# LayerNorm 1 of a retention and mixture-of-experts layer: folded into centred weights and scaled evictions instead of normalized and transposed tiles

### What does this kernel compute?

```python
def _layernorm(x, axis=-1, eps=1e-05):
    m = jnp.mean(x, axis=axis, keepdims=True)
    v = jnp.var(x, axis=axis, keepdims=True)
    return (x - m) / jnp.sqrt(v + eps)

def _L0_attn_ref(x, Wq, Wk, Wv, Wg, Wo, g_norm_w):       # x: 2 x 1024 x 128, 4 heads, dk 32, dv 64
    q, k = _apply_rotary((x @ Wq.T), (x @ Wk.T))         # reshaped to heads
    v = x @ Wv.T
    scores = jnp.einsum('bhtd,bhsd->bhts', q * dk ** -0.5, k) * decay_mask[None]
    o = jnp.einsum('bhts,bhsd->bhtd', scores, v)
    rms = jax.lax.rsqrt(jnp.mean(o * o, axis=-1, keepdims=True) + EPS)
    g = x @ Wg.T
    return ((o * rms * g_norm_w) * (g * jax.nn.sigmoid(g))) @ Wo.T

x = x + _L0_attn_ref(_layernorm(x), Wq, Wk, Wv, Wg, Wo, g_norm_w)
x = x + _L0_ffn_ref(_layernorm(x), ...)   # 8 experts, top 2, and a shared expert, hidden 128
```

### What does the change do?

The reading of x for attention no longer goes through LayerNorm. The mean is taken out of the weights: on TensorE each of three parts of the weights is multiplied by the matrix I - 1/128 (CEN), and the result is split. x is loaded a second time, laid out by features (xt, arranged on the host, held in the buffer CB until the experts need it), and split as it is. The factor 1/sqrt(var + eps) is applied where results leave PSUM: to the gates by ScalarE's scale, and to the values as its square (once for v, once for k of the same token). The factor of q cancels in the root-mean-square norm, and the norm's epsilon, in a column of SQ, is multiplied by var + eps to make up for it. The low parts of x are now made by GpSimd, the first q and k projection is one unsplit float32 product, and the weights and the first x come as whole blocks of 128 KB.

```diff
+        XT = CB[:, 0:GROUPS, :].rearrange("r g n -> r (g n)")
+        WF = YM[:, 0:QK]
...
+        def early(g, p):
+
+            return p if g == 0 else g + 1
+
+        def early_tiles(j):
+            return slice(2 * j, 2 * j + 2) if j < 2 else slice((j - 1) * TILES, j * TILES)
+
+        def early_cols(j):
+            t = early_tiles(j)
+            return slice(t.start * P, t.stop * P)
+
+        def ring_cols(j):
+            return (slice(0, 2 * P), slice(2 * P, 4 * P), slice(0, GC), slice(0, GC), slice(0, GC))[j]
+
+        W_PART = (slice(0, QK), slice(QK, QK + HV), slice(QK + HV, QK + 2 * HV))
...
-        def load_first_x(eng, b):
-            eng.dma_start(X[:, b * P:(b + 1) * P], x[b, 0:P, :]).then_inc(ld_x[0].sem, 16)
+        def load_xt(eng, j):
+            c = early_cols(j)
+            dst = XT[:, c].rearrange("r (n k) -> r n k", k=2 * P)
+            eng.dma_start(dst, xt[c.start // (2 * P):c.stop // (2 * P)].rearrange("n r k -> r n k")).then_inc(ld_xt[j].sem, 16)
...
-            load_first_x(sp, 0)
+            load_xt(sp, 0)
+            load_x(sp, 0)
+            load_xt(sp, 1)
+            load_rotary(0)
             load_x(sp, 1)
-            load_rotary(0)
+            load_rotary(1)
+            load_xt(sp, 2)
             load_x(sp, 2)
-            load_rotary(1)
             load_x(sp, 3)
             sp.dma_start(CN[:, :], const).then_inc(ld_c.sem, 16)
             load_rotary(2)
             load_rotary(3)
+            load_xt(sp, 3)
             sp.dma_start(WO[:, :, :], wot).then_inc(ld_wo.sem, 16)
             sp.dma_start(GN[:, :], gnw).then_inc(ld_gn.sem, 16)
             sp.dma_start(GW[:, :], gatew).then_inc(ld_gw.sem, 16)
             sp.dma_start(UW[:, :], upw).then_inc(ld_up.sem, 16)
+            load_xt(sp, 4)
...
+            pool.memset(CEN[:, :], -1.0 / P).then_inc(cen_fill.sem, 1)
+            pool.wait_ge(cen_fill.sem, 1)
+            pool.affine_select(out=CEN[:, :], in_=CEN[:, :], compare_op=ALU.not_equal, fill=1.0 - 1.0 / P, base=0,
+                               pattern=[[-1, P]], channel_multiplier=1).then_inc(cen.sem, 1)
...
+            def rstd1(j):
+                t = early_tiles(j)
+                n = t.stop - t.start
+                pool.wait_ge(mv1.sem, t.stop // 2)
                 pool.tensor_scalar(VE1[:, t], MV1[:, t, 1], EPS, None, ALU.add).then_inc(ve1.sem, 1)
-                pool.wait_ge(ve1.sem, ve1.at(g, p))
-                pool.tensor_tensor(RS1[:, t], VE1[:, t], NHALF[:, 0:2], ALU.pow).then_inc(rs1.sem, 1)
+                pool.wait_ge(ve1.sem, ve1.at(j))
+                pool.tensor_tensor(RS1[:, t], VE1[:, t], NHALF[:, 0:n], ALU.pow).then_inc(rs1.sem, 1)
+                pool.wait_ge(rs1.sem, rs1.at(j))
+                pool.tensor_tensor(RV1[:, t], RS1[:, t], RS1[:, t], ALU.mult).then_inc(rv1.sem, 1)
+
+            def square_eps(g, p):
+
+                pool.wait_ge(ve1.sem, ve1.at(early(g, p)))
+                if g:
+                    pool.wait_ge(ss.sem, ss.at(g - 1, p))
+                pool.tensor_scalar(SQ[:, p, :, :, DV], VE1[:, tiles(g, p)].unsqueeze(1).to_broadcast([P, H, 2]), DV * EPS, None,
+                                   ALU.mult).then_inc(sq_eps.sem, 1)
+
+            def low_x(j):
+                c = ring_cols(j)
+                r = 0 if j < 2 else (j - 1) % 2
+                pool.wait_ge(xh1.sem, xh1.at(j))
+                pool.tensor_tensor(XL1[:, r, c], XT[:, early_cols(j)], XH1[:, r, c].bitcast(F32), ALU.subtract).then_inc(xl1.sem, 1)
...
-            rstd1(1, 1)
+            low_x(0)
+            low_x(1)
+            rstd1(0)
+            rstd1(1)
+            square_eps(0, 0)
+            square_eps(0, 1)
+            low_x(2)
+            rstd1(2)
             fold_norm()
             low_experts()
-            rstd1(2, 0)
-            rstd1(2, 1)
             rms(0, 0)
             normalize_out(0, 0)
-            rstd1(3, 0)
-            rstd1(3, 1)
+            low_x(3)
+            square_eps(1, 0)
+            rstd1(3)
             rms(0, 1)
             normalize_out(0, 1)
+            square_eps(1, 1)
+            rstd1(4)
+            low_x(4)
...
-            load_first_x(act, 1)
-            act.dma_start(W[:, 0:QK], wqkvg[:, 0:QK]).then_inc(ld_w[0].sem, 16)
-            act.dma_start(W[:, QK:], wqkvg[:, QK:]).then_inc(ld_w[1].sem, 16)
+            for i in (0, 2, 1):
+                act.dma_start(W[:, W_PART[i]], wqkvg[i]).then_inc(ld_w[i].sem, 16)
...
-            def x1_norm(g, p):
-                act.wait_ge(nm1.sem, pair(g, p) - max(NORM1, FOLD) + 1)
-                for b in range(2):
-                    t = g * TILES + 2 * p + b
-                    last = act.activation(XN1[:, g % 2, (2 * p + b) * P:(2 * p + b + 1) * P], X[:, t * P:(t + 1) * P],
-                                          ACT.Identity, bias=NM1[:, t:t + 1], scale=RS1[:, t:t + 1])
-                last.then_inc(xn1.sem, 1)
-
-            def x1_hi(g, p):
-                act.wait_ge(t1.sem, t1.at(g, p))
-                act.copy(XH1[:, g % 2, two(p)], place("x1_t", g, p)[:, 0:2 * P]).then_inc(xh1.sem, 1)
+            def x1_hi(j):
+                act.wait_ge(ld_xt[j].sem, 16)
+                if j > 2:
+                    for done in (qk, g_ps, v_ps):
+                        act.wait_ge(done.sem, done.at(j - 3, 1))
+                act.copy(XH1[:, 0 if j < 2 else (j - 1) % 2, ring_cols(j)], XT[:, early_cols(j)]).then_inc(xh1.sem, 1)
 
             def values(g, p):
                 act.wait_ge(v_ps.sem, v_ps.at(g, p))
-                if pair(g, p) < FOLD:
-                    act.wait_ge(rs1.sem, rs1.at(g, p))
-                    for b in range(2):
-                        last = act.activation(V[:, slot(g, p), b], place("proj_v", g, p)[:, b * HV:(b + 1) * HV], ACT.Identity,
-                                              scale=RS1[:, 2 * pair(g, p) + b:2 * pair(g, p) + b + 1])
-                else:
-                    last = act.copy(V[:, slot(g, p)].rearrange("r b n -> r (b n)"), place("proj_v", g, p))
+                act.wait_ge(rv1.sem, rv1.at(early(g, p)))
+                for b in range(2):
+                    last = act.activation(V[:, slot(g, p), b], place("proj_v", g, p)[:, b * HV:(b + 1) * HV], ACT.Identity,
+                                          scale=RV1[:, 2 * pair(g, p) + b:2 * pair(g, p) + b + 1])
                 last.then_inc(v_sb.sem, 1)
...
-                if pair(g, p) < FOLD:
-                    act.wait_ge(rs1.sem, rs1.at(g, p))
-                    for b in range(2):
-                        last = act.activation(SG[:, slot(g, p), b], place("proj_g", g, p)[:, b * HV:(b + 1) * HV], ACT.Silu,
-                                              scale=RS1[:, 2 * pair(g, p) + b:2 * pair(g, p) + b + 1])
-                else:
-                    last = act.activation(SG[:, slot(g, p)].rearrange("r b n -> r (b n)"), place("proj_g", g, p), ACT.Silu)
+                act.wait_ge(rs1.sem, rs1.at(early(g, p)))
+                for b in range(2):
+                    last = act.activation(SG[:, slot(g, p), b], place("proj_g", g, p)[:, b * HV:(b + 1) * HV], ACT.Silu,
+                                          scale=RS1[:, 2 * pair(g, p) + b:2 * pair(g, p) + b + 1])
                 last.then_inc(sg.sem, 1)
...
             def split_w(i):
-                c = slice(0, QK) if i == 0 else slice(QK, QK + 2 * HV)
-                act.wait_ge(ld_w[i].sem, 16)
-                act.copy(WH[:, c], W[:, c]).then_inc(w_hi.sem, 1)
+                src = bA[:, i, 0:QK] if i else WF
+                act.wait_ge((w_ps[i] if i else w_full).sem, 1)
+                act.copy(WH[:, W_PART[i]], src).then_inc(w_hi[i].sem, 1)
...
+            x1_hi(0)
             split_w(0)
-            x1_hi(0, 0)
+            split_w(2)
+            x1_hi(1)
             split_w(1)
-            x1_hi(0, 1)
             gates(0, 0)
             gates(0, 1)
-            x1_norm(1, 0)
             values(0, 0)
             values(0, 1)
             qk_sb(0, 0)
-            x1_hi(1, 0)
+            x1_hi(2)
             split_experts()
-            x1_norm(1, 1)
             values(1, 0)
             split_biases()
-            x1_hi(1, 1)
             qk_sb(0, 1)
             squares(0, 0)
             gates(1, 0)
             values(1, 1)
             qk_sb(1, 0)
-            x1_norm(2, 0)
-            x1_norm(2, 1)
             gates(1, 1)
-            x1_hi(2, 0)
+            x1_hi(3)
             transposed_out(0, 0)
             squares(0, 1)
-            x1_hi(2, 1)
             qk_sb(1, 1)
-            x1_norm(3, 0)
             gates(2, 0)
             gates(2, 1)
+            x1_hi(4)
             squares(1, 0)
...
             def stats1(g, p):
                 n = pair(g, p)
-                dve.wait_ge(ld_x[n].sem, 16 if n else 32)
+                dve.wait_ge(ld_x[n].sem, 16)
...
-            def x1_bias(g, p):
-                t = tiles(g, p)
-                dve.wait_ge(rs1.sem, rs1.at(g, p))
```

(189 more changed lines are left out.)

15 lines of the change are left out of this document (removed), and 4 rows, old and new, of the table PLACE.

### What did one profiled run look like?

The page is one execution under the profiler, slowest core; times in us unless marked ns, Lnnn a source line. Parts: engine busy times, 40 slices in busy tenths (PEclk is TensorE's granted clock), DMA queues, the critical chain, the costliest instruction groups (busy, mean ns, idle before and its releaser), DMA issues.

```text
span 134.0 us, 3604 instructions
## 1 busy us (share of the span) xinstructions
PE 128.3 (96%) x1359; PEld 101.3 (76%) x1359; DVE 104.5 (78%) x335; ACT 71.0 (53%) x138; POOL 45.0 (34%) x64
## 2 busy tenths in 40 slices
PE   5989999999999999999999999999999999999991
PEld 5977888989889886797686668866566656789991
DVE  3889999999989989839989942999646444498783
ACT  3459978546665248743462676227637444445240
POOL 6624599381847021609331350840020000000000
PEclk9999999999999999999999999999999999999999
DMA  3999900000000000284000004940069300000022
GB/s 96 309 371 326 346 26 5 0 5 2 5 0 5 0 5 0 92 361 188 0 0 5 0 5 152 393 165 0 5 199 397 116 0 0 0 0 0 0 86 78
DMA packets 8661, 12.53 MB, mean 94 GB/s; under 512 B 1298, under 2 KB 5676, under 8 KB 8644
## 3 DMA queue, kind: packets, MB, share of 16 engines
q1 hardware_dynamic: 7940, 11.71, 25.2%
q10 hardware_dynamic: 704, 0.59, 1.5%
HBM read 11.20 MB, written 1.10 MB: 92 GB/s over the span
## 4 chain that ended last, share of the span: by engine, by line
PE 86%; DVE 4%; DMA 4%; ACT 2%; issue 2%; ACTq 1%; DVEq 0%
PE bY L1294 18%; PE bU L1118 10%; PE bU L1119 8%; PE bU L1120 8%; PE bA L1194 6%; PE bA L1267 5%; PE bA L1162 4%; PE bU L1213 4%; DMA W<-wqkvg 4%; PE bU L1204 2%; PE bA L1188 2%; PE bU L1154 2%; PE bM L1239 1%; PE bM L1213 1%; PE bM L1233 1%
## 5 line engine op out<-in xcount | busy, mean ns | idle before, releaser
L517 ACT ACTIVATE HB<-bU,UB 128x512 f32<-128x512 f32 x36 | 24.7, 687 | 29.3 <-PE bU L1120 28.5
L1294 PE MATMUL bY<-HG,DW 128*128 128x512 f32 x48 | 24.6, 594 | 0.0
L1118 PE MATMUL bU<-XH,UWH 128*128 128x512 f32 x36 | 22.9, 635 | 0.0
L906 DVE TENSOR_TENSOR HG<-CB,HB 128x512 f32<-128x512 f32 x24 | 15.8, 684 | 5.8 <-ACT HB L517 4.2
L363 POOL TENSOR_TENSOR RR<-SS,NHALF 128x8 f32<-128x8 f32 x8 | 13.1, 1641 | 18.5 <-DVE SS L794 18.5
L1119 PE MATMUL bU<-XL,UWH 128*128 128x512 f32 x36 | 14.2, 395 | 0.0
L1120 PE MATMUL bU<-XH,UWL 128*128 128x512 f32 x36 | 14.2, 394 | 0.0
L775 DVE TENSOR_TENSOR SC<-bA,MASK 128x512 f32<-128x512 f32 x16 | 10.2, 678 | 1.9 <-PE bA L1162 1.9
L377 POOL TENSOR_SCALAR VE<-MV 128x2 f32<-128x2 f32 x8 | 2.4, 303 | 25.2 <-DVE MV L819 25.2
L1118 PE MATMUL bU<-WH,XH 128*128 128x256 f32 x34 | 10.5, 308 | 0.1
L1118 PEld LDWEIGHTS bU<-XH,UWH 128*128 128x128 f32 x36 | 6.8, 189 | 4.6 <-issue 4.1
(11 more groups left out here) (177 smaller groups left out, 303.5 us busy)
## 6 DMA issues: line engine op xcount, KB each, us to landing
CB<-scratch SPq DMA_DIRECT2D x12, 512.0 KB, 5.7
ROT<-rotary_tables SPq DMA_DIRECT2D x8, 256.0 KB, 4.7
X<-x SPq DMA_DIRECT2D x7, 128.0 KB, 5.0
out<-OUT SPq DMA_DIRECT2D x7, 128.0 KB, 3.0
UW<-upw SPq DMA_DIRECT2D x1, 576.0 KB, 5.3
DW<-dnw SPq DMA_DIRECT2D x1, 576.0 KB, 4.4
W<-wqkvg ACTq DMA_DIRECT2D x1, 256.0 KB, 4.7
W<-wqkvg ACTq DMA_DIRECT2D x1, 128.0 KB, 2.9
```

Of the source, the lines that this page charges most:

```text
L517: act.activation(HB[:, k, :], bU[(g * (E + 1) + k) % 2][:, :], ACT.Silu, bias=UB[:, e:e + 1]).then_inc(hid.sem, 1)
L906: dve.tensor_tensor(HG[:, k % RING, :], CB[:, k - 1, :], HB[:, k, :], ALU.mult).then_inc(gated.sem, 1)
L1118: pe.matmul(out_, ah, bh, start=start, stop=False)
L1294: pe.matmul(bY[:, :], DW[:, e * P:(e + 1) * P], HB[:, 0, :] if k == 0 else HG[:, k % RING, :], start=(k == 0), stop=(k == E)).then_inc(dow ...
```

### How fast was the old version?

| what | value |
|---|---|
| time, median of 3 runs | 136.29 us (135.94 to 136.64) |
| the profiled execution: its time, its span | 135.79 us, 134.0 us |
| TensorE matmul busy | 128.3 us, 96% |
| VectorE busy | 104.5 us, 78% |
| ScalarE busy | 71.0 us, 53% |
| GpSimd busy | 45.0 us, 34% |
| VectorE busy from 10 to 15, 15 to 20, 20 to 25, 25 to 30, 30 to 40 us | 4.97, 4.93, 4.97, 4.96, 9.51 us |
| GpSimd busy in the same stretches | 1.75, 4.83, 3.78, 3.59, 4.60 us |
| moved by DMA in slices 2 to 5 of 40 (3.35 us each) | 309, 371, 326, 346 GB/s |
| the load of UW | 576 KB, 5.3 us from issue to landing |
| the granted TensorE clock | full in every slice |

### Did it help?

Change in run time: +2.1%.

The change made the kernel slower: 139.0 us (138.69 to 139.03) against 136.46 us (135.94 to 137.59), ratio 1.0209 with an interval of 1.0182 to 1.0236. The spans of the two profiled executions are 137.3 and 134.0 us.

What follows compares the result with a forecast made beforehand. From about 15 us TensorE's work and hidden waits were taken to bound the kernel, before that a ladder of loads and small evictions. 136.3 - 0.7 - 1.4 - 0.7 = 133.5 us, range 131.6 to 135.8.

Steps and rivals of the forecast that it cites:

- The first scores were to start some 2 us earlier: Ladder of loads and small evictions at the start: three weight loads, no LayerNorm centring or transposes; scores 2 us earlier.
- UW was to land near 14.2 us, so that 0.7 us of the early start would be kept: ScalarE's order: UW's split, ahead of the second group's values, ends near 15.4 us; 0.4 us gained, 0.7 taken.
- The transposes that leave TensorE were to save 1.4 us: TensorE after 16 us: five pairs of transposes of normalized x leave, 0.2 to 0.37 us each; 1.4 us taken.
- VectorE was to lose some 5 us of work, worth 0.7 us: VectorE, 95 to 99% busy from 10 to 40 us, loses low-part subtractions, biases, centrings; 0.7 us for hidden waits.
- The strongest way to the other side: UW lands near 16 us, GpSimd's low parts stall TensorE in early groups: 137.5 us; slower by over 0.5%: 0.10.

### Why was the prediction wrong?

The main cause: after the change the evictions of gates and values wait for 1/std, and it comes late out of VectorE's and GpSimd's queues. Before, 1/std was applied ahead of the projections, or was there long before it was needed (for the gates of the second pair at 6.44 us, and they started at 9.67). The second cause are long subtractions on GpSimd, which hold up VectorE's sums. In the profiled executions 2.6 of the 3.3 us of difference were lost ahead of the first attention product, where TensorE waited 1.60 and 0.81 us for evictions that were held up by 1/std and 0.79 us for a low part of x; the other 0.7 us were lost between the second and the third product, where it waited 0.20 and 0.43 us for VectorE. With the scale replaced by a constant the kernel took 137.74 us instead of 139.0; with GpSimd's long subtractions cut short as well, 136.33, level with the kernel before in the same comparison (135.9 us, ratio 1.0023). Cutting them short also takes work out of GpSimd's own queue; no run separates that from the hold-up of VectorE.

- **The first scores were to start some 2 us earlier.** This step failed. They started at 14.72 instead of 13.50 us, 1.2 us later. The new way through weights and low parts gained little: the projections of the gates began at 7.57 instead of 7.96 us. And the eviction behind them was not followed: the gates of the second pair waited 1.36 us for a 1/std that GpSimd finished at 11.28 us. VectorE had finished the statistics of that pair only at 9.82 us, because they stood behind the first rotary products, and GpSimd had waited 0.56 us for them. TensorE's next projection waits for those gates. With the statistics put first and all work kept, the gates started 0.9 us earlier and the kernel took 138.13 us. With the scale replaced by a constant and the subtractions cut short, the first scores started at 13.48 us, level with before and not earlier.
- **UW was to land near 14.2 us, so that 0.7 us of the early start would be kept.** UW landed near 15.0 us, but its split waited for nothing; the values behind it started at 18.16 us, because the square of 1/std was ready only at 18.06. In place of a gain of 0.7 us there was a loss of 2.6 us up to the first attention product (19.64 against 17.03 us). Late loads were not the cause: with x loaded earlier the kernel took 139.31 us.
- **The transposes that leave TensorE were to save 1.4 us, 0.28 us for each of five pairs.** They saved about 0.2 us. From the first to the fifth attention product, a stretch that holds the transposes of four of these pairs before, the two kernels can be compared where neither cause disturbs: the kernel before, and the changed kernel with a constant scale and GpSimd's long subtractions cut short. The sums over the four steps, from the stretches of each kernel (span, then busy time of TensorE (PE), its weight loads (PEld), VectorE (DVE), ScalarE (ACT), GpSimd (POOL)), of the kernel before:

```profile
sum 28.63, PE 28.63 PEld 25.57 DVE 27.79 ACT 16.85 POOL 17.38; mean PE 7.16 PEld 6.39 DVE 6.95 ACT 4.21 POOL 4.35
```

and of the changed kernel with both edits:

```profile
sum 28.41, PE 28.37 PEld 24.73 DVE 26.79 ACT 15.30 POOL 17.58; mean PE 7.09 PEld 6.18 DVE 6.70 ACT 3.82 POOL 4.39
```

  TensorE shows as busy nearly all the time in both, with less work in the second, so its busy time was no proof that its work set the pace. From the third product to the end, the kernel before, the kernel after and the one with both edits all take 102.7 us, though in the kernel before two pairs still had their transposes to come. What does set the pace was not tested. A likely candidate, argued only: scores, masking, attention, squares and gating follow each other through the one PSUM buffer bA, about 7 us a pair in both kernels.
- **VectorE was to lose some 5 us of work, worth 0.7 us, and GpSimd to have room, except before 30 us.** The exception was named, but the sum has no term for it, and both collisions fell into it. VectorE's work shrank, but two of its sums took 2.21 and 1.77 us instead of 0.68, and the third attention product fell back another 0.7 us there. The first of them met the subtraction of UW, which is no new work: it had moved behind new steps of GpSimd, from 15.06 to 18.89 us. GpSimd's busy share (34% before, 38% after) said nothing of where its instructions would meet VectorE's. By the Trainium skill, "SBUF — State Buffer", section "SBUF: two separate sides", VectorE and GpSimd share a port pair, and an instruction of VectorE with two SBUF inputs and one of GpSimd that reads SBUF exclude each other for their whole length. The trace agrees: the two sums of the changed kernel, the first with constant scale and both with the statistics first ended 0.54 or 0.55 us after the GpSimd instruction that they met.
- **The strongest way to the other side was that UW lands near 16 us and that low parts queued on GpSimd make TensorE wait at each pair, 137.5 us.** The engine was the right one, the mechanism in part: one direct wait for a low part (0.79 us) was there, but the larger ones were for 1/std, and the time was 139.0 us. UW landed near 15.0 us, and its split waited for nothing.

Cutting the subtractions alone gave 138.94 us, and its median decides nothing: in three of its four executions TensorE's mean granted clock was 0.986 to 0.988 (the traced one of them ran at half clock from 17.4 to 20.8 us), and the fourth, at 0.999, took 137.8 us. So how the 2.7 us between 139.0 and 136.33 split between the two causes is known only roughly: 1.3 us for the scale alone, 1.4 us for the subtractions once the scale is out of the way.

### What carries over to other kernels?

When a normalization is moved behind the matmul, the statistics move from the load side to the eviction, so put them first in every queue that they pass (here that gave back 0.9 us), and check at each eviction which of its operands comes last. Work handed to an engine with a low busy share is not free where it meets, or pushes older work into, instructions that it holds up (here sums of 0.68 us took up to 2.41): look at what the other engine does in those microseconds, not at the averages. A load that the chain of waits passes through need not be worth its length: here its consumer had stood idle for 0.28 us of 6.44, and loading it earlier gave nothing.

### What was unexpected of the hardware?

TensorE's clock fell to half without a long pause. With the low parts cut short it was granted 1.2 GHz from about 17.4 to 20.8 us (from the shares 0.72 and 0.58 of the first and last slice); ahead of that its work had come in bursts, 3.94 us busy from 10 to 17 us, and no single wait shown in that time was longer than 1.6 us. The kernel after, with 3.91 us busy in the same 7 us, kept 2.4 GHz in its profiled execution; another of its four executions had a mean clock of 0.984. The Trainium skill, "TensorE: Matmul & The Clock Gate", section "What's actually happening", has the clock set by how busy TensorE has been of late, which fits the first of the two; why the second kept its clock, these runs do not show. Nor does a lower mean clock always show in the time: the kernel with constant scale was fastest in its one execution at 0.985 (137.18 us against 137.74 to 138.06), in which the gates of the second pair also started 0.5 us earlier than in the kernel with a constant scale and the low parts cut short, which ran at full clock (9.62 against 10.12 us).
